# Opening stage in two parts, a 512-column activation in two banks, and a norm applied on VectorE

## The edit

- First norm: the root over eight tiles becomes two roots over four, the first ahead of the small rows' preparation; the exponentials wait for their half.
- Second norm: statistics of groups 0 to 2 go from VectorE to ScalarE; only group 3 stays on VectorE.
- ScalarE also turns its sum of squares into variance plus epsilon, which GpSimd did ahead of the roots of the third and the last norm.
- Last layer: `up1` and its Gelu work on two halves of 256 columns, the second in the free half of the bank that holds the transposed low-rank rows; `down1` is split alike.
- Last norm: VectorE adds the negated mean and multiplies with the root; the product "shift" on GpSimd and the activation on ScalarE go.
- The lists of all engines are put in a new order (shown in part).

```diff
 PE_HEAD
-    mix:0 mix:1 prep kv:0 mix:2 kv:1 kv:2 kv:3 mix:3 turn:0 turn:1 logits:0 turn:2 logits:1 fbup:0:0 turn:3 logits:2
-    fbup:0:1 logits:3 fbup:0:2 fbup:0:3 fbup:1:0 rank:0 ...
+    mix:0 mix:1 kv:0 kv:1 mix:2 kv:2 kv:3 prep mix:3 turn:0 turn:1 fbup:0:0 fbup:0:1 logits:0 fbup:0:2 logits:1
+    turn:2 fbup:0:3 logits:2 turn:3 logits:3 fbup:1:0 fbup:1:1 rank:0 ...
 DVE_HEAD
-    ekv:0 scan:0 ekv:1 scan:1 ekv:2 scan:2 mixer:0 mixer:1 ekv:3 mixer:2 scan:3 stat1:0 stat1:1 stat1:2 mixer:3
-    xlow:0 xlow:1 stat1:3 wrlow split:0 xlow:2 pick:0 split:8 xlow:3 pick:1 pick:2 pick:3 choose ...
+    ekv:0 scan:0 ekv:1 scan:1 ekv:2 scan:2 mixer:0 mixer:1 ekv:3 scan:3 mixer:2 xlow:0 xlow:1 mixer:3 split:8
+    stat1:3 wrlow split:0 pick:0 xlow:2 pick:1 xlow:3 pick:2 pick:3 choose ...
 ACT_HEAD
-    ek:0 ek:1 ek:2 stat0:0 stat0:1 stat0:2 stat0:3 ek:3 wr split:8 er:0 er:1 er:2 er:3 split:0 prep kv:0 kv:1 kv:2
-    kv:3 norm1:0 norm1:1 norm1:2 rows:0 rows:1 norm1:3 rows:2 rows:3 fbup:0:0 ...
+    ek:0 ek:1 ek:2 stat0:0 stat0:1 stat0:2 stat0:3 er:0 ek:3 er:1 wr split:8 split:0 er:2 er:3 kv:0 kv:1 stat1:0
+    stat1:1 norm1:0 prep norm1:1 kv:2 kv:3 rows:0 stat1:2 rows:1 fbup:0:0 norm1:2 norm1:3 rows:2 fbup:0:1 rows:3 ...
 POOL_HEAD
-    bias rows fold root0 x1:0 x1:1 x1:2 root1:0 root1:1 root1:2 x1:3 root1:3 masks
+    bias root0:0 rows root0:1 fold x1:0 x1:1 root1:0 root1:1 x1:2 x1:3 root1:2 root1:3 masks
 ACT_TAIL (from exp:2 on, Exp and Gelu steps alone)
-    exp:2 up1:0 exp:3 exp:4 up1:1 exp:5 up1:2 up1:3 exp:6 exp:7 up1:4 up1:5 up1:6 up1:7
+    exp:2 up1:0:0 up1:0:1 exp:3 up1:1:0 up1:1:1 exp:4 up1:2:0 up1:2:1 exp:5 up1:3:0 exp:6 up1:3:1 up1:4:0 exp:7 up1:4:1 ...
...
+        H1 = (ps_h1[:, 0:2 * P], ps_low[:, 2 * P:4 * P])
...
 root0 (GpSimd)
-                    spread(0, 0, NB, NB)
-                    nc.gpsimd.tensor_tensor(rstd[:, 0, :], ve[:, 0, :], minus_half[:, :], ALU.pow).then_inc(rstd_ok[0], 1)
+                    h, = a
+                    ts = slice(h * NB // 2, (h + 1) * NB // 2)
+                    spread(0, h * NB // 2, (h + 1) * NB // 2, (h + 1) * NB // 2)
+                    nc.gpsimd.tensor_tensor(rstd[:, 0, ts], ve[:, 0, ts], minus_half[:, 0:NB // 2],
+                                            ALU.pow).then_inc(rstd_ok[0], 1)
...
 root3, root5 (GpSimd)
-                    spread(2, a[0], a[0] + 1, a[0] + 1)
-                    root(2, a[0], a[0] + 1, None)
+                    root(2, a[0], a[0] + 1, a[0] + 1)
...
-                    spread(4, a[0], a[0] + 1, a[0] + 1)
-                    root(4, a[0], a[0] + 1, None, shifted=True)
+                    root(4, a[0], a[0] + 1, a[0] + 1)
...
 moment (ScalarE), after the sum of squares
+                nc.scalar.activation(ve[:, i, t:t + 1], ssq[:, i, t:t + 1], ACT.Identity,
+                                     scale=(1.0 / (D * S_X * S_X) if i == 1 else 1.0 / D),
+                                     bias=eps_col[:, i % 2:i % 2 + 1]).then_inc(ve_ok[i], 1)
...
+                elif name == "stat1":
+                    g, = a
+                    act.wait_ge(x1_ok, g + 1)
+                    for t in range(g * GT, g * GT + GT):
+                        moment(1, t, x[:, t, :], on[:, t, :])
...
                 elif name == "er":
-                    act.wait_ge(norm0_ok, 1)
+                    act.wait_ge(norm0_ok, a[0] // 2 + 1)
...
 norm5: from ScalarE
-                    nc.scalar.activation(xn[:, t, :].rearrange("p (r q) -> p q r", r=FB),
-                                         x3[:, t, :].rearrange("p (q r) -> p q r", r=FB), ACT.Identity,
-                                         scale=rstd[:, 4, t:t + 1], bias=shift[:, 4, t:t + 1]).then_inc(norm5_ok, 1)
 to VectorE
+                    nc.vector.tensor_scalar(xn[:, t, :].rearrange("p (r q) -> p q r", r=FB),
+                                            x3[:, t, :].rearrange("p (q r) -> p q r", r=FB),
+                                            neg_mean[:, 4, t:t + 1], rstd[:, 4, t:t + 1], ALU.add,
+                                            ALU.mult).then_inc(norm5_ok, 1)
...
 up1 (ScalarE)
-                    nc.scalar.activation(hid1[:, t % 2, :, :].rearrange("p r t -> p (r t)"), ps_h1[:, :],
+                    nc.scalar.activation(hid1[:, t % 2, 2 * h:2 * h + 2, :].rearrange("p r t -> p (r t)"), H1[h],
                                          ACT.Gelu).then_inc(hid1_ok, 1)
...
 up1 (TensorE)
-                        pe.wait_ge(hid1_ok, t)
+                        pe.wait_ge(hid1_ok, 2 * t - 1 + h)
+                        if h:
+                            pe.wait_ge(low_ok, t)
                     pe.wait_ge(T5_ok, t + 1)
-                    for j in range(FB):
-                        d = ps_h1[:, j * P:(j + 1) * P]
+                    for i in range(2):
+                        j, d = 2 * h + i, H1[h][:, i * P:(i + 1) * P]
...
 down1 (TensorE)
-                    pe.wait_ge(hid1_ok, t + 1)
-                    pe.wait_ge(odd_ok, t + 1)
-                    if t:
-                        pe.wait_ge(y_ok, t)
-                    for r in range(FB):
+                    pe.wait_ge(hid1_ok, 2 * t + h + 1)
+                    if h == 0:
+                        pe.wait_ge(odd_ok, t + 1)
+                        if t:
+                            pe.wait_ge(y_ok, t)
+                    for r in (2 * h, 2 * h + 1):
```

More of the change, by code:

```diff
@@ L63 @@
 PE_HEAD = in_order("""
-    mix:0 mix:1 prep kv:0 mix:2 kv:1 kv:2 kv:3 mix:3 turn:0 turn:1 logits:0 turn:2 logits:1 fbup:0:0 turn:3 logits:2
-    fbup:0:1 logits:3 fbup:0:2 fbup:0:3 fbup:1:0 rank:0 fbup:1:1 fbup:1:2 fbup:1:3 gather:0 rank:1 rank:2 up:0
+    mix:0 mix:1 kv:0 kv:1 mix:2 kv:2 kv:3 prep mix:3 turn:0 turn:1 fbup:0:0 fbup:0:1 logits:0 fbup:0:2 logits:1
+    turn:2 fbup:0:3 logits:2 turn:3 logits:3 fbup:1:0 fbup:1:1 rank:0 fbup:1:2 rank:1 fbup:1:3 gather:0 rank:2 up:0
     gather:1 rank:3 down:0 up:1 back:0 gather:2 rank:4 down:1 up:2 back:1 gather:3 rank:5 down:2 up:3 back:2
@@ L76 @@
-    yout:7 weights
+    ekv:0 scan:0 ekv:1 scan:1 ekv:2 scan:2 mixer:0 mixer:1 ekv:3 scan:3 mixer:2 xlow:0 xlow:1 mixer:3 split:8
+    stat1:3 wrlow split:0 pick:0 xlow:2 pick:1 xlow:3 pick:2 pick:3 choose elig:0 rank:0 elig:1 onehot:0 rank:1
+    elig:2 onehot:1 low:0 rank:2 elig:3 split:1 low:1 rank:3 elig:4 onehot:2 split:2 yout:0 onehot:3 low:2 rank:4
+    elig:5 onehot:4 split:3 yout:1 low:3 rank:5 elig:6 onehot:5 split:4 yout:2 low:4 rank:6 elig:7 onehot:6 split:5
+    yout:3 low:5 rank:7 onehot:7 split:6 yout:4 low:6 slots split:7 yout:5 low:7 yout:6 yout:7 weights
@@ L84 @@
+    stat1:1 norm1:0 prep norm1:1 kv:2 kv:3 rows:0 stat1:2 rows:1 fbup:0:0 norm1:2 norm1:3 rows:2 fbup:0:1 rows:3
+    fbup:0:2 fbup:0:3 fbup:1:0 fbup:1:1 fbup:1:2 fbup:1:3 high:0 split:1 up:0 split:2 high:1 down:0 up:1 split:3
+    high:2 down:1 up:2 split:4 high:3 down:2 up:3 split:5 high:4 down:3 up:4 split:6 high:5 down:4 up:5 split:7
+    high:6 down:5 up:6 high:7 down:6 up:7 gap down:7
 """)
 POOL_HEAD = in_order("""
-    bias rows fold root0 x1:0 x1:1 x1:2 root1:0 root1:1 root1:2 x1:3 root1:3 masks
+    bias root0:0 rows root0:1 fold x1:0 x1:1 root1:0 root1:1 x1:2 x1:3 root1:2 root1:3 masks
@@ L89 @@
     fbdown:0 fbdown:1 fbdown:2 fbdown:3 turn3:0 query:0 esum:0:0 turn3:1 esum:0:1 query:1 eback:0 esum:1:0 esum:1:1
[L90 to L97, removed]
+    turn3:2 query:2 eback:1 vsum:0:0 vsum:0:1 wo:0 var:0 esum:2:0 esum:2:1 eback:2 vsum:1:0 vsum:1:1 turn3:3 turn5:0
+    query:3 wo:1 lora:0 turn3:4 var:1 up1:0:0 query:4 up1:0:1 esum:3:0 down1:0:0 esum:3:1 down1:0:1 vsum:2:0
+    vsum:2:1 eback:3 low:0 wo:2 join1:0 esum:4:0 var:2 turn5:1 esum:4:1 lora:1 turn3:5 up1:1:0 query:5 eback:4
+    up1:1:1 vsum:3:0 vsum:3:1 down1:1:0 wo:3 down1:1:1 turn5:2 turn3:6 esum:5:0 var:3 lora:2 low:1 esum:5:1 up1:2:0
+    join1:1 query:6 eback:5 up1:2:1 vsum:4:0 vsum:4:1 down1:2:0 turn3:7 down1:2:1 wo:4 low:2 query:7 turn5:3 var:4
+    esum:6:0 join1:2 lora:3 esum:6:1 up1:3:0 eback:6 vsum:5:0 vsum:5:1 up1:3:1 wo:5 down1:3:0 esum:7:0 var:5 turn5:4
+    esum:7:1 down1:3:1 lora:4 eback:7 low:3 up1:4:0 join1:3 vsum:6:0 vsum:6:1 up1:4:1 down1:4:0 wo:6 turn5:5
+    down1:4:1 lora:5 var:6 low:4 up1:5:0 join1:4 up1:5:1 vsum:7:0 vsum:7:1 down1:5:0 turn5:6 wo:7 down1:5:1 var:7
+    lora:6 low:5 up1:6:0 join1:5 up1:6:1 down1:6:0 turn5:7 down1:6:1 lora:7 low:6 up1:7:0 join1:6 up1:7:1 down1:7:0
+    down1:7:1 low:7 join1:7
 """)
@@ L100 @@
     fall:0 fall:1 fall:2 join:0 fall:3 query:0 eprod:0 join:1 query:1 eprod:1 soft1:0 join:2 soft2:0 vprod:0 soft1:1
[L101 to L104, removed]
@@ L105 @@
-    out:7
+    query:2 eprod:2 soft2:1 stat4:0 vprod:1 x3:0 join:3 soft1:2 join:4 norm5:0 soft2:2 query:3 eprod:3 stat4:1
+    vprod:2 x3:1 query:4 eprod:4 norm5:1 soft1:3 join:5 out:0 stat4:2 join:6 soft2:3 x3:2 vprod:3 soft1:4 norm5:2
+    query:5 eprod:5 join:7 soft2:4 stat4:3 vprod:4 x3:3 out:1 soft1:5 query:6 eprod:6 norm5:3 soft2:5 stat4:4
```

(101 more changed lines are left out.)

3 lines of the change are left out of this document (removed).

## The computation

```python
x = x + tanh(g_xattn[0]) * birwkv(layernorm(x), ctx, ctx, w, u)       # sigmoid(r) * (Af+Ab+cur*v)/(Bf+Bb+cur)
x = x + tanh(g_ffn[0])   * moe(layernorm(x), ...)                     # 8 experts, top 2, capacity 320, dense fallback
x = x + tanh(g_xattn[1]) * head_attention(layernorm(x), ctx, ctx, ...)  # 16 x 16 heads per token, layer norm, Wo
x = x + tanh(g_ffn[1])   * lora_ffn(layernorm(x), W1, b1, W2, b2, scale) # 128 -> 512, Gelu, 512 -> 128, plus token products
```

## The kernel as it stood

| what | value |
|---|---|
| median of 3 runs | 213.97 us (212.88 to 214.51) |
| profiled execution: time, span | 212.75 us, 211.0 us |
| busy: PE, DVE, ACT, POOL | 166.1, 138.4, 107.7, 88.2 us |
| chain that ended last: PE, DVE, POOL, issue, ACT, DMA | 44%, 28%, 9%, 8%, 6%, 4% |
| 155 to 170 us, busy of 15 us: PE, DVE, ACT, POOL | 13.38, 14.22, 11.26, 9.68 us |
| 195 to 211 us, busy of 16 us: PE, DVE, ACT, POOL | 11.53, 1.56, 6.27, 3.91 us |
| granted PE clock, 30 to 45 us | 0.67 of full speed |

### Profiler output for the unedited kernel

The page is one execution under the profiler, slowest core; times in us unless marked ns, Lnnn a source line. Parts: engine busy times, 40 slices in busy tenths (PEclk is TensorE's granted clock), DMA queues, the critical chain, the costliest instruction groups (busy, mean ns, idle before and its releaser), DMA issues.

```text
span 211.0 us, 3571 instructions
## 1 busy us (share of the span) xinstructions
PE 166.1 (79%) x1144; PEld 134.1 (64%) x1144; DVE 138.4 (66%) x371; ACT 107.7 (51%) x301; POOL 88.2 (42%) x139
## 2 busy tenths in 40 slices
PE   0394961895799999999893866749988999979883
PEld 0393840433577777776792655648986988959872
DVE  1985999755488765542236499968999987881100
ACT  3957228594455445546212233245856964565641
POOL 3992234800000000000067886788476765465430
PEclk9999698569999999999997599988999999999999
DMA  6409940030001111100201111010000000000000
GB/s 209 146 5 303 387 153 2 3 100 0 3 0 31 33 34 31 31 24 11 62 26 25 40 37 28 12 25 16 0 0 3 13 13 3 14 3 16 13 17 21
DMA packets 9315, 9.98 MB, mean 47 GB/s; under 512 B 1608, under 2 KB 6223, under 8 KB 9297
## 3 DMA queue, kind: packets, MB, share of 16 engines
q1 hardware_dynamic: 8784, 8.71, 12.8%
q0 software_dynamic: 512, 1.05, 1.9%
HBM read 7.90 MB, written 1.84 MB: 46 GB/s over the span
## 4 chain that ended last, share of the span: by engine, by line
PE 44%; DVE 28%; POOL 9%; issue 8%; ACT 6%; DMA 4%; SPq 0%; DVEq 0%; POOLq 0%; ACTq 0%
PE ps_mix L1149 8%; PE ps_logit L1170 4%; PE ps_turn L1170 4%; POOL rstd L411 4%; PE ps_work L1041 3%; PE ps_work L1042 3%; PE ps_mix L1200 3%; PE ps_work L1043 3%; DVE bwd L961 3%; DVE mixed L781 3%; DVE fwd L961 2%; PE ps_mix L1086 2%; DVE src L995 2%; POOL wd L426 2%; DVE x L938 2%
## 5 line engine op out<-in xcount | busy, mean ns | idle before, releaser
L426 POOL DMA_INDIRECT wd<-y_rows,index x16 | 19.2, 1203 | 68.1 <-DMA y_rows<-y_sb 64.2
L411 POOL TENSOR_TENSOR rstd<-ve,minus_half 128x1 f32<-128x1 f32 (+1 forms) x28 | 23.7, 847 | 10.5 <-DVE ve L1001 5.1
L1084 PE MATMUL ps_mix<-ident,fwd 128*128 128x128 f32 x16 | 5.8, 364 | 13.7 <-DVE bwd L765 10.6
L1149 PE MATMUL ps_mix<-onehot,xh 128*128 128x320 f16 (+1 forms) x64 | 16.1, 286 | 0.5 <-DVE onehot L868 0.5
L1149 PE MATMUL ps_mix<-onehot,xl 128*128 128x320 f16 (+1 forms) x64 | 15.9, 286 | 0.0
L620 ACT ACTIVATE hid<-ps_work,col 128x320 f32<-128x320 f32 x32 | 14.2, 532 | 2.8 <-PE ps_work L1043 2.8
L868 DVE TENSOR_SCALAR onehot<-iota_s,slot 128x320 f16<-128x320 f16 (+1 forms) x64 | 13.7, 286 | 0.0
L399 POOL TENSOR_SCALAR ve<-ssq 128x1 f32<-128x1 f32 (+1 forms) x17 | 8.4, 496 | 11.5 <-ACT yfb L543 11.3
L1257 PE MATMUL ps_rank<-u_sb,even 128*128 128x128 f32 x64 | 12.6, 279 | 0.0
L1253 PE MATMUL ps_rank<-xT,w1u 128*128 128x128 f32 x64 | 12.5, 276 | 0.0
L1084 PEld LDWEIGHTS ps_mix<-ident,fwd 128*128 128x128 f32 x16 | 3.1, 193 | 14.4 <-DVE bwd L765 11.0
(11 more groups left out here) (222 smaller groups left out, 511.9 us busy)
## 6 DMA issues: line engine op xcount, KB each, us to landing
w_stage<-w_up SPq DMA_DIRECT2D x9, 256.0 KB, 5.3
wd<-w_down SPq DMA_DIRECT2D x9, 256.0 KB, 5.6
y_rows<-y_sb SPq DMA_DIRECT2D x8, 128.0 KB, 1.8
ctxT_sb<-ctxT SPq DMA_DIRECT2D x1, 512.0 KB, 3.6
...
even<-xn SPq DMA_DIRECT2D x32, 0.5 KB
...
```

Source lines behind the costliest of these rows:

```text
L411: nc.gpsimd.tensor_tensor(rstd[:, i, a:b], ve[:, i, a:b], minus_half[:, 0:b - a], ALU.pow).then_inc(root_step if shifted else rstd_ok[i], 1)
L426: nc.gpsimd.indirect_dma_start(out=y_got[:, i, t, :], out_offset=None, in_=y_rows[:, :], in_offset=bass.IndirectOffsetOnAxis(ap=index[:, i ...
L1149: last = mm(ps_mix[k][:, 0:SEEN[t]], part[:, t, :], onehot[:, e % 2, t, 0:SEEN[t]], start=(n == 0), stop=(n == NB - 1))
```

## Forecast, written ahead of the run

It took VectorE to carry the opening and to be nearly full, like TensorE, in the last layers. Opening 4.0 us plus drain 1.5 us, full stretch zero, gave 5.5 us: 208.5 us, range 203.5 to 213.0 us.

## Measured

Change in run time: -3.9%.

| kernel | time, us (median) | ratio to before, 95% interval |
|---|---|---|
| before | 213.53 (212.88 to 214.51) | |
| after | 205.25 (204.84 to 205.63) | 0.9608 [0.9561, 0.9655] |

A forecast was written before the change was run, and what follows sets the result against it.

The forecast's parts named there:

- 4.0 us from the opening: Opening, up to the ranking: 5.0 us gained at the last mixer step, of which 4.0 us is kept.
- nothing from the full stretch: Last two layers: moved norm adds about 0.35 us a tile to full VectorE, GpSimd disturbs it less; counted zero.
- 1.5 us from the drain: Last three tiles: half the down projection starts under the second Gelu, norm and root shorten; about 0.5 us a tile.
- VectorE's wait of 3.12 us: Before the first mixer step: exponentials directly follow ScalarE's statistics once the root is halved, so 3.12 us goes.
- 2.84 us of statistics: VectorE, ahead of the last mixer step: three of four statistics rounds move to ScalarE, so most of 2.84 us goes.
- less 0.9 us: Before the last mixer step: two residual subtractions now stand in front of it, costing about 0.9 us.
- 5.0 us at the last mixer step: Opening on VectorE: wait and statistics removed, less the residual subtractions, make 5.0 us at the mixer.
- took 1.0 us off: After the mixer: fallback matmuls before the ranking and later rows for keys and values cut 5.0 to 4.0 us.
- The strongest other way: Full stretch: four table loads (5.1 us), eight VectorE norms (2.8 us) on the path, opening 4 us: 218 us; no own chance.
- the forecast loads: ScalarE, new order of Exp and Gelu: about four table loads on top of 4 + 3, 1.28 us each.

## Afterwards

### Why the total was near and its parts were not

The prediction was 208.5 us, as 4.0 us from the opening, nothing from the full stretch of the last two layers (from the first to the last value product, the second wide VectorE product of a tile's attention), and 1.5 us from the drain (from the last value product to the last output step). Measured were 205.25 us. The main causes are two. First, the ranking of the second expert's tokens, two small matmuls, stands ahead of the first gather in TensorE's list: with this one word moved alone the old kernel took 210.0 us instead of 213.35 us, and 2.4 us of that lie between the first two one-hots, the VectorE steps that build the gathers' matrices. Second, the tail's lists are in a new order that uses the two halves and the new norm path: with the old opening kept, and the ranking early, the whole new tail took 205.9 us, 4.1 us less than the early ranking alone, and the drain got 4.0 us shorter.

**The opening, 4.0 us: right in what it removes, wrong in what stays.** The prediction took away VectorE's wait of 3.12 us before the first mixer step (which forms the first layer's quotient) and 2.84 us of statistics (of the second norm, though it calls them the first's), less 0.9 us, and counted 5.0 us at the last mixer step. The first mixer step did come 2.82 us earlier (15.25 us), and the statistics did go. The step that failed is the next one: the last mixer step started at 32.61 us against 32.41 us. The prediction named the later rows for the keys and values and took 1.0 us off for that and for the fallback matmuls together; that term was too small. It also put at nothing the time of the moved statistics on ScalarE, where they took 4.6 us ahead of the first normed tiles. TensorE idled 4.56 us for the rows, ran the first keys and values at a granted clock of 0.50 (the 1.2 GHz level), and VectorE then waited 4.94 us for what came behind them and behind the statistics. With the whole opening put back, and only the ranking kept early, the changed kernel took 205.91 us against 205.25 us, a difference within the noise.

**What the prediction did not see: the place of one ranking.** It costed the opening by durations and waits up to the last mixer step and had no term for what else moved in TensorE's first list. VectorE's wait of 2.27 us for this ranking, with 4.68 us between the first two one-hots, stood in the trace before; in the changed kernel the distance is 2.31 us. The page "PSUM — Partial Sum Buffer" of the Trainium skill, section "Engine vs sequencer instructions", says that matmuls start and complete in program order and that the other compute engines' queues are strict first-in first-out. The trace agrees: in the kernel before, the ranking's operand was ready at 47.11 us, the end of a VectorE step of 0.17 us that began at 46.94 us, and the matmul ran at 50.77 us, right after the gather's last one at 50.66 us.

**The full stretch, zero: about right.** It took 60.88 us instead of 61.89 us. Added to the early ranking in the old order, the halves left it as it was (61.57 against 61.51 us), the new norm path took 1.1 us out of it, and the new order gave 0.4 us back. The strongest other way, table loads and VectorE norms on the path there, didn't come about: the forecast loads came (11 instead of 7), VectorE took the norm at 0.40 us a tile, and still the stretch got shorter. With the old opening, the early ranking, the halves and the new norm path, the kernel took 208.4 us in the old order of the tail with its 7 loads, and 205.9 us in the new one with its 11. The Trainium skill, "ScalarE: Activation LUTs", section "What ACT_TABLE_LOAD costs", gives about 1283 ns for the load, and 1283 ns is the mean in the trace; for every switch to a different set it gives about 2.66 us, with a drain. In the trace of the changed kernel one copy ends at 169.94 us, the load runs from 169.96 us to 171.24 us and the Gelu starts at 171.26 us, so the switch took 1.3 us; the measurement decides.

**The drain, 1.5 us: right in direction, too small, and for a part of the reason.** It got 4.0 us shorter. The prediction ascribed its gain to the halves and to the shorter norm path. Put into the old order one after the other, they took 0.7 us and 0.5 us out of the drain, 1.2 us together, near the 1.5 us. The other 2.8 us come from the order, for which the prediction had no term: with the same parts in the old order the drain was 20.6 us, in the new one 17.8 us. The trace shows where: the residual of tile 5, the sum that ends its attention layer, starts 4.87 us ahead of the last value product instead of 1.77 us, and the residual of tile 7 follows that product by 8.57 us instead of 11.29 us. The order in its turn needs the parts, at least in the places that they take there: with the 512 columns back in one bank the changed kernel took 210.6 us, with the old norm path 211.2 us. A single blocked tile is not the whole cause: with the square, variance, root and residual of tile 4 and the copy of tile 5 moved ahead in the old order, the drain stayed at 20.6 us. Which moves of the new order are needed stays open.

So it was partly luck that the forecast total came within 3.3 us of the time: an opening term that didn't come (4.0 us, of which 0.7 us by the medians stayed) stood in for a ranking that wasn't counted (3.4 us).
